# The first image's input transposes use PSUM banks 7 and 3 in turn

## What was changed

For image 0 the odd turns fill bank 3 and the even ones bank 7, and a turn waits for the copy of the turn two before it. For the later images every turn fills bank 7 and waits for the copy just before it, as before; the semaphore's starting credit rises by one, and their wait is written so that it comes to the same. All engines run the same instructions in the same order.

```diff
--- before.py
+++ after.py
@@ -225,7 +225,7 @@
         gathered = [[sem(f"gathered{s}{u}") for u in range(GT)] for s in range(2)]
         stored = [sem(f"stored{s}") for s in range(2)]
 
-        a_turned, a_kept = step("a_turned", 2 * NG, 2 * XS), step("a_kept", 2 * NG, 1)
+        a_turned, a_kept = step("a_turned", 2 * NG, 2 * XS), step("a_kept", 2 * NG, 2)
         stats_done = [step(f"stats_done{l}") for l in range(4)]
         mean_ready, mean_ps, var_ready, var_ps, ve_ready, pow_done, gn_ready = (
             [step(f"{n}{l}", 1) for l in range(4)]
@@ -275,6 +275,9 @@
 
         def gn_bank(layer):
             return 3 if layer == 3 else 7
+
+        def turn_bank(im, c):
+            return 3 if im == 0 and c % 2 == 1 else 7
 
         def qt_bank(g):
             return g if g >= NG - 2 else 3
@@ -836,7 +839,7 @@
             def turn_in(im, c):
                 g, cols = c // 2, slice(c % 2 * 2 * P, (c % 2 + 1) * 2 * P)
                 dve.wait_ge(*a_turned.after(im, c))
-                v.tensor_copy(XT[:, im % 2, :, g, cols], bank(7).rearrange("p (k n) -> p k n", k=KC)).then_inc(a_kept.sem, 1)
+                v.tensor_copy(XT[:, im % 2, :, g, cols], bank(turn_bank(im, c)).rearrange("p (k n) -> p k n", k=KC)).then_inc(a_kept.sem, 1)
                 if c % 2 == 1:
                     dve.wait_ge(*a_kept.after(im, c))
                     stat(im, g, 0)
@@ -1203,14 +1206,14 @@
             def turn_in(im, c):
                 g, n = c // 2, im * NG + c // 2
                 pe.wait_ge(loaded[n % XS], 16 * (n // XS + 1))
-                pe.wait_ge(*a_kept.room(im, c, 1))
+                pe.wait_ge(*a_kept.room(im, c, 2 if im == 0 else 1))
                 if im > 1:
                     if c == 0:
                         pe.wait_ge(*l3_qlo.after(im - 2, NG - 1))
                     pe.wait_ge(*f_half.after(im - 2, c))
                 for u in range(2):
                     for k in range(KC):
-                        ins = tr(PS[:, 7, (2 * k + u) * P:(2 * k + u + 1) * P],
+                        ins = tr(PS[:, turn_bank(im, c), (2 * k + u) * P:(2 * k + u + 1) * P],
                                  xin[:, n % XS, c % 2 * 2 + u, k * P:(k + 1) * P], ident[:, :])
                 ins.then_inc(a_turned.sem, 1)
```

## The computation

```python
def _gn(v, G=32, eps=1e-5):            # mean and variance over the whole image and 8 channels
    ...
# layer 0: nearest of 1024 code vectors of 256 numbers
x = x + take(E.T, argmin(sum(n*n) + sum(E*E) - 2*n@E))          # n = _gn(x)
# layer 1: attention inside each image row
x = x + sigmoid(f @ g.T) @ h                                    # f, g, h = projections of _gn(x)
# layer 2: a gate from a softmax over 4096 x 4096 outer products of projections
x = x + sigmoid(x2 @ softmax(x0[:, :, None] * x1[:, None, :], axis=1)) * n
# layer 3: linear attention with 4 heads, output projection, layer norm
x = x + _layer_norm(context @ q @ w_out + b_out) * gamma + beta
```

## Where the time went without the edit

| What | Value |
|---|---|
| Median of three runs | 5643.53 us (5635.43 to 5649.11) |
| The profiled execution's own time | 5627.42 us |
| Its span | 5625.5 us |
| TensorE matmul busy | 5257.4 us (93%) |
| VectorE busy | 4119.8 us (73%) |
| ScalarE busy | 3973.7 us (71%) |
| GpSimd busy | 1925.4 us (34%) |
| Mean granted TensorE clock | 0.966 |
| Chain that ended last, by engine | PE 66%; ACT 13%; DVE 11%; issue 6% |

### One profiled run, no edit

One profiled execution on the slowest core, in us unless ns is written; L12 is line 12 of the kernel. 1 busy time (PEld: TensorE's weight loads), 2 busy tenths in 40 slices (PEclk: granted clock), 3 DMA queues, 4 the chain that ended last, 5 costly groups with the idle time before them and its releaser, 6 DMA issues.

```text
span 5625.5 us, 113928 instructions
## 1 busy us (share of the span) xinstructions
PE 5257.4 (93%) x44520; PEld 2742.7 (49%) x44520; DVE 4119.8 (73%) x8686; ACT 3973.7 (71%) x6017; POOL 1925.4 (34%) x1588
## 2 busy tenths in 40 slices
PE   7799999999999999999999999999999999999986
PEld 3435446363553645446364553645446364453624
DVE  8467677777777777677777777777777777777725
ACT  1467868677785877868677785877868677776793
POOL 2224243342423424243341423424243252423412
PEclk9899999999999999999999999999999999999996
DMA  2010201102011020201102011020201102011000
GB/s 81 9 38 13 66 26 40 46 7 71 21 61 31 13 66 15 65 27 39 47 7 70 22 61 31 13 66 14 64 28 36 47 11 69 23 57 34 3 31 31
DMA packets 163252, 211.22 MB, mean 38 GB/s; under 512 B 13216, under 2 KB 146080, under 8 KB 162720
## 3 DMA queue, kind: packets, MB, share of 16 engines
q1 hardware_dynamic: 138144, 136.79, 7.6%
q0 software_dynamic: 24576, 67.14, 4.1%
HBM read 136.78 MB, written 67.11 MB: 36 GB/s over the span
## 4 chain that ended last, share of the span: by engine, by line
PE 66%; ACT 13%; DVE 11%; issue 6%; POOL 2%; DMA 1%; ACTq 0%; DVEq 0%; POOLq 0%; SPq 0%
PE PS L1179 33%; PE PS L1356 15%; PE PS L1347 6%; ACT n_x L504 3%; DVE stats L833 2%; PE PS L1451 2%; PE PS L1213 2%; PE PS L1237 2%; PE PS L1290 2%; ACT big L576 2%; ACT xin L504 2%; ACT work L543 1%; ACT soft L576 1%; ACT attn L553 1%; ACT o_x L504 1%
## 5 line engine op out<-in xcount | busy, mean ns | idle before, releaser
L576 ACT ACTIVATE big<-PS 128x1024 f32<-128x1024 f32 x1376 | 1365.3, 1024 | 454.9 <-PE PS L1347 393.4
L576 ACT ACTIVATE soft<-PS 128x1024 f32<-128x1024 f32 x672 | 675.9, 1024 | 349.7 <-PE PS L1347 342.2
L399 POOL DMA_INDIRECT quant_H<-emb_t,idx x512 | 487.4, 952 | 980.0 <-DVE idx L857 788.1
L1179 PE MATMUL PS<-e_hi,n_hi 128*128 128x512 f16 x2048 | 781.4, 382 | 17.6 <-POOL n_lo L392 8.5
L1179 PE MATMUL PS<-e_lo,n_hi 128*128 128x512 f16 x2048 | 778.0, 380 | 0.0
L1179 PE MATMUL PS<-e_hi,n_lo 128*128 128x512 f16 x2048 | 777.7, 380 | 0.0
L1356 PE MATMUL PS<-big,w 128*4 128x512 f32 x5504 | 750.1, 633 | 0.0
L833 DVE BATCH_NORM_STATS2 stats<-XT 128x6 f32<-128x512 f32 x1024 | 651.8, 684 | 14.4 <-POOL XT L415 4.7
L857 DVE FIND_INDEX8 idx<-m,work 128x8 uint32<-128x1024 f32 x512 | 622.5, 1220 | 0.0
L1347 PE MATMUL PS<-rhs,lhs 12*128 12x512 bf16 x4096 | 556.0, 393 | 62.2 <-ACT big L576 38.7
L851 DVE CUSTOM_DVE_ANT_0 work<-PS,e_bias,m 128x512 f32<-128x512 f32 x512 | 384.2, 750 | 211.7 <-PE PS L1179 205.8
(11 more groups left out here) (208 smaller groups left out, 10817.4 us busy)
## 6 DMA issues: line engine op xcount, KB each, us to landing
xin<-x SPq DMA_DIRECT2D x128, 512.0 KB, 3.9
out<-yout SPq DMA_DIRECT2D x128, 512.0 KB, 2.9
quant_H<-emb_t,idx POOLq DMA_INDIRECT x512, 2.8
XT<-emb SPq DMA_DIRECT2D x1, 1024.0 KB, 6.0
XT<-wh SPq DMA_DIRECT2D x1, 256.0 KB, 5.7
XT<-wqv SPq DMA_DIRECT2D x1, 256.0 KB, 5.8
XT<-wk SPq DMA_DIRECT2D x1, 128.0 KB, 5.7
w_sb<-w SPq DMA_DIRECT2D x1, 128.0 KB, 5.4
```

The source lines that it names most:

```text
L399: nc.gpsimd.indirect_dma_start(quant[:, g % 2, u, :], None, emb_t, bass.IndirectOffsetOnAxis(ap=idx[:, t % (2 * GT), 0:1], axis=0),).then_ ...
L576: nc.scalar.activation(E[h % 3][:, z * 1024:(z + 1) * 1024], bank(2 * z, 2), ACT.Exp).then_inc(exped.sem, 1)
L1179: ins = mm(dst, a, b, start=first and j == 0, stop=last and j == 2)
```

## Expected

With two banks VectorE's copies and statistics were to set the pace of the first image's turns, 2.73 us per group against 3.92 us. The first matmul of the means comes 9.1 us earlier: 5643.5 - 9.1 = 5634.4 us, range 5624 to 5645.

## Timing with the edit

About level: a run takes 0.22% less time than it did.

The change made the kernel faster by 0.22%. The median is 5626.05 us (5619.15 to 5632.04, 13 launches) beside 5638.59 us (5632.21 to 5649.11, 13 launches) for the kernel before; the ratio is 0.9978, 95% interval 0.9969 to 0.9986. The three launches of before that stood at hand for the prediction had a median 4.9 us above that of the 13.

What follows compares the result with a forecast made beforehand.

Steps and rivals of the forecast that it cites:

- That one bank makes the engines alternate: First 46 us: TensorE and VectorE take turns on one bank, a turn costing 1.96 us, with TensorE idle 0.88 us before each.
- That VectorE would set the pace: First image's turns with two banks: VectorE needs 2.73 us per group against 3.92 us before; TensorE needs about 2.25 us.
- The size, 9.1 us: First matmul of the means comes at about 37.0 instead of 46.13 us, 9.1 us earlier.
- That the eight matmuls with the squares end after VectorE's means: Behind turn 15: they still end after VectorE's means are ready, so the means' first matmul keeps its 5.55 us distance.
- That the loads keep up: First image's loads: they land 3.8 us after issue and can be issued more than 5 us before their turn.
- That the whole lead reaches the end: After the means' first matmul: everything later depends on it, so the 9.1 us should reach the end whole.
- Just short of 0.2%: Whole kernel: 5634.4 us, 0.16% less; chances 0.34 faster, 0.60 within 0.2%, 0.06 slower.
- A lower clock as the way to a slower end: Later stretch: half a per cent less granted clock over 5257 us of busy TensorE costs 26 us, about 5660 us; slower 0.06.

## Looking back

### Why the prediction was right in its mechanism and short in its size

The main cause of the measured gain is the overlap of TensorE's transposes with VectorE's copies and statistics in the first image. With one bank a group of two turns took 3.92 us; with two it takes 2.51 us. From the first group's second copy to the last group's that is seven groups, 9.9 us, and the first matmul of the group means, on which all later work depends, started at 36.01 us instead of 46.13 us. With two banks but the old wait, a group took 3.92 us again and the time was that of the kernel before (ratio 1.0001, interval 0.9991 to 1.0011). So what counts is the wait that the second bank makes unnecessary: with it alone put back, the gain was gone.

**That one bank makes the engines alternate: right.** Before, TensorE waited 17.4 us for copies and VectorE 8.9 us for turns (a turn is one fill of a bank by four transposes) between 14 and 42 us; 6.1 us of the 17.4 us was one wait at the start, while VectorE was still busy with the codebook's preparation. After, VectorE waited for nothing there.

**That VectorE would set the pace: right.** Four banks left a group at 2.51 us. Eight more passes of statistics per group made it 12.00 us, which is 2.51 us and the 9.5 us of VectorE's added work.

**The size, 9.1 us: a step was mis-sized.** The prediction took a group as two copies of 0.72 us and 1.29 us of statistics, 2.73 us. It measured 2.51 us. The 0.72 us was a copy of 0.69 us with the gap to the instruction that waited for it. The two copies of a group now follow each other without a wait and take 1.27 us together, 1.31 us with the gap to the statistics (21.12 to 22.43 us) instead of 1.44 us; and the next pair, which waits for nothing either, starts 1.20 us behind the start of the statistics (23.63 us), before their 1.28 us are over. So a group is 0.22 us shorter than forecast. Over six groups that is 1.3 us; with a start 0.1 us earlier (14.17 us) copy 13 (turns and copies are numbered from 0), which frees the bank of the last turn, ended at 29.9 us, where 31.4 us was forecast. The last turn used 1.1 us of that: it began near 30.4 us (half-way through the 1.94 us of the last two turns from 29.47 us), because the turn before it was still on TensorE (the two take 1.94 us together). From there to the means' matmul it is 5.6 us, beside a forecast of 5.55 us. So the lead was 10.1 us instead of 9.1 us.

The Trainium skill, "VectorE: DVE Perf Modes", section "Two Vector instructions with no wait between them", says that a held instruction, one with an operand that starts in another group of 32 partitions than the operand last read from, or written to, the same memory, starts only when every earlier VectorE instruction has finished. The copies and the statistics here all start at partition 0, so by that rule none of them is held, and the trace agrees: two copies of 0.69 us each take 1.27 us as a pair.

**That the eight matmuls with the squares end after VectorE's means: right in one profile, not in another.** In the first profile of the change the copy that gives VectorE's means starts at 34.59 us and the eight matmuls last until 36.01 us. In a second profile of the same kernel the eight matmuls took 3.60 us instead of 4.97 us, and TensorE waited 0.69 us for VectorE's means. There the means' matmul started at 35.17 us, a lead of 11.0 us.

**That the loads keep up: right.** Between 14 and 32 us the changed kernel waited for no load; they landed 3.9 us after their issue. With four banks TensorE met a load that was not there twice, 2.7 us in all, and the copies still kept their 2.51 us.

**That the whole lead reaches the end: right.** With eight more passes of statistics per group the first matmul of the means came 74.8 to 75.6 us later, and the kernel ended 75.2 us later (mean of 4 launches against 24, standard error 2.3 us). In the first profile of the change, the lead of 10 us still stood at 871 us to 0.2 us.

**"Just short of 0.2%": wrong by a little.** The likeliest case was a time within 0.2%; the measured ratio is 0.9978, with an interval from 0.9969 to 0.9986 that holds the bound. The forecast 5634.4 us lies 8.35 us above the measured 5626.05 us. Of that, 4.9 us is the starting point (5643.53 us was the median of three launches, 5638.59 us that of thirteen), 1.0 us is the mis-sized lead, and 2.4 us is what the medians differ by beyond the lead. In a second series the same kernel gave 0.9985 (0.9976 to 0.9994). Over all launches, the kernels without the overlap (the one before, and the one with two banks and the old wait) had a mean of 5639.9 us (51 launches) and the change 5627.7 us (24): 12.2 us, with a standard error of 1.2 us. The profiled executions put the means' matmul at 46.13 and 46.55 us without the overlap and at 36.01 and 35.17 us with it, 10.8 us apart. The 1.4 us that remain are about one standard error, and whether anything stands behind them stays open.

**A lower clock as the way to a slower end: not borne out, but it hid the gain in the profile.** The profiled execution of the change is 4.6 us longer than that of before. It lost 3.9 us of its lead near 900 us, where the granted clock was 0.95 against 0.99. A second profile of the same kernel had 0.99 there and kept its lead of 8.5 us, and lost 3.7 us between 3239 and 3369 us instead, where its clock was 0.95. Most of the wrong order of the two spans comes from the other execution: from 4049 us on to the last layer, before's profiled execution gained on all four other profiles without added work, by 6.9 to 13.9 us. The kernel with two banks and the old wait, with a first stretch like its own, was 4.4 us behind it in the end. Over the launches that have a clock, the mean granted clock is 0.9636 without the overlap (38 launches) and 0.9636 with it (24). So the clock doesn't explain the gain, and the launches show no lower clock with the change.

### What to carry to other kernels

Where a producer and a consumer share one buffer, take the cycle before (the sum of both and their hand-overs) and put the slower engine's own work in its place; read that work from rows in which its instructions follow each other without a wait, since here rows with waits made it 9% too long. A gain ahead of everything else was worth, here, the lead of the first instruction that all later work depends on. To price 10 us in 5600, compare the same instruction in two traces and many launches of both kernels, and not two profiled spans, which here stand in the wrong order.

### What the runs showed of the hardware beyond that

The granted clock in the records starts at 1.00 and doesn't tell TensorE's pace before its first recorded step. The table by stretch of the kernel before reads 1.00 up to 43 us:

```profile
15.00:43.00 28.00, 16.52 (x58) 10.85 (x59) 18.88 (x29) 0.00 (x0) 0.00 (x0) 1.00 0.47 132
```

Yet the weight loads of the eight matmuls with the squares, one for each matmul, start 0.85 us apart at first and 0.43 us apart behind (start us, us, engine):

```profile
42.32 0.33 PEld L1191 LDWEIGHTS PS<-XT,ones 128*128 128x128 f32 x1 [0.52 <-issue]
...
43.17 0.33 PEld L1191 LDWEIGHTS PS<-XT,ones 128*128 128x128 f32 x1 [0.52 <-issue]
...
44.42 0.19 PEld L1191 LDWEIGHTS PS<-XT,ones 128*128 128x128 f32 x1 [0.24 <-issue]
...
44.85 0.19 PEld L1191 LDWEIGHTS PS<-XT,ones 128*128 128x128 f32 x1 [0.24 <-issue]
```

The factor of two says that the first ones ran at the lower of the two levels (1.2 GHz) and the last ones at the higher (2.4 GHz), all under a granted clock of 1.00. The eight took 4.83 us so; in the second profile of the change, with loads 0.43 us apart from the start, they took 3.60 us. With one bank every turn took 1.08 or 1.09 us, with 0.88 us of standing before it. With two banks a pair of turns took mostly 1.92 or 1.94 us, with 0.57 us of standing before it, and in each profile of the change and in that with four banks one pair took 1.22 or 1.23 us. That of the first profile of the change:

```profile
24.45 1.22 PE L1216 MATMUL PS<-ident,xin 128*128 128x128 f32 x8 [0.59 <-DVE XT L842]
```

The Trainium skill, "TensorE: Matmul & The Clock Gate", section "Part 1: The HAM clock gate (the "warmup" mystery)", calls the lower level the default state, which activity ends; the traces agree in so far as the slow level comes first in each of them, and the fast turns are seen only with more than one bank, where TensorE stands still less; with two banks and eight more passes of statistics, and 10 us of standing before each pair, all pairs took 1.94 us.

When TensorE takes the higher level in this stretch differs between executions of one kernel. The first profile of the change had it at 24.45 us (the row above) and was back at 1.94 us for a pair at 29.47 us; the second was fast at 29.82 us. So the same eight matmuls took 4.97 and 3.60 us. That moved the means' matmul by 1.2 us, measured from VectorE's second copy (21.84 and 20.64 us), and no more, as VectorE then comes last.
